# Working the last route of each expert layer before its slots, in a two-layer convolution and mixture-of-experts kernel

**Trace summary.** The page is one execution under the profiler, slowest core; times in us unless marked ns, Lnnn a source line. Parts: engine busy times, 40 slices in busy tenths (PEclk is TensorE's granted clock), DMA queues, the critical chain, the costliest instruction groups (busy, mean ns, idle before and its releaser), DMA issues.

```text
span 518.9 us, 11545 instructions
## 1 busy us (share of the span) xinstructions
PE 419.1 (81%) x3104; PEld 387.7 (75%) x3104; DVE 293.5 (57%) x1073; ACT 234.2 (45%) x505; POOL 307.2 (59%) x358
## 2 busy tenths in 40 slices
PE   5998596759897799999848577678789889999990
PEld 3586375759797799999717466668778789999990
DVE  5956886746632223336899578867675223333552
ACT  2875646247553345545434502304754343555550
POOL 6420576725777777776561104775477777777751
PEclk9999889789998999999978877779799898999995
DMA  7900012312213323356075000131221333333835
GB/s 238 342 16 1 1 51 61 81 52 63 74 52 93 110 81 104 106 159 236 32 262 149 1 1 31 47 95 52 78 70 51 87 101 84 103 101 109 285 138 172
DMA packets 40939, 51.47 MB, mean 99 GB/s; under 512 B 7888, under 2 KB 28752, under 8 KB 40752
## 3 DMA queue, kind: packets, MB, share of 16 engines
q1 hardware_dynamic: 32240, 32.90, 21.9%
q0 software_dynamic: 8640, 17.84, 10.1%
HBM read 28.79 MB, written 21.92 MB: 98 GB/s over the span
## 4 chain that ended last, share of the span: by engine, by line
PE 37%; DVE 34%; issue 8%; POOL 7%; DMA 5%; SPq 3%; ACT 3%; DVEq 2%; POOLq 0%
PE psum L978 14%; PE psum L992 14%; DVE stats L1109 5%; POOL slot_x L596 4%; POOL result L607 3%; DVEq L1428 2%; DVE w_tile L1431 2%; PE psum L965 2%; DVE x_sb L1214 2%; DVE xn L1144 2%; SPq L432 1%; SPq L431 1%; DMA result<-qkv 1%; DMA qkv<-slot_x 1%; PE psum L918 1%
## 5 line engine op out<-in xcount | busy, mean ns | idle before, releaser
L596 POOL DMA_INDIRECT slot_x<-xn,slot x128 | 126.9, 991 | 90.8 <-issue 32.8
L978 PE MATMUL psum<-xg_t,w_tile 128*128 128x128 f32 x1136 | 160.4, 287 | 21.9 <-DVE xg_t L1430 18.6
L607 POOL DMA_INDIRECT result<-qkv x142 | 139.0, 979 | 52.8 <-issue 29.3
L978 PEld LDWEIGHTS psum<-xg_t,w_tile 128*128 128x128 f32 x1136 | 145.9, 201 | 26.9 <-DVE xg_t L1430 25.4
L992 PE MATMUL psum<-w_sb,h_t 128*128 x1136 | 158.5, 285 | 2.1 <-ACT h_t L747 1.9
L992 PEld LDWEIGHTS psum<-w_sb,h_t 128*128 128x128 f32 x1136 | 145.8, 201 | 2.9 <-issue 2.6
L747 ACT ACTIVATE h_t<-psum 128x512 f32<-128x512 f32 x142 | 84.7, 596 | 132.6 <-PE psum L978 132.5
L1430 DVE COPY xg_t<-psum 128x128 f32<-128x128 f32 x142 | 41.4, 292 | 161.4 <-PE psum L965 141.6
L753 ACT ACTIVATE qkv<-psum,qkv 128x128 f32<-128x128 f32 x142 | 52.1, 367 | 50.3 <-PE psum L992 50.3
L1431 DVE COPY w_tile<-w_sb 128x512 f32 x142 | 62.5, 440 | 0.6 <-issue 0.6
L965 PE MATMUL psum<-ident,qkv 128*128 128x128 f32 x142 | 40.2, 284 | 13.7 <-DMA qkv<-slot_x 13.2
(11 more groups left out here) (225 smaller groups left out, 449.8 us busy)
## 6 DMA issues: line engine op xcount, KB each, us to landing
qkv<-slot_x SPq DMA_DIRECT2D x142, 65.0 KB, 1.9
qkv<-result SPq DMA_DIRECT2D x16, 512.0 KB, 4.8
w_sb<-in_L_ffn_W SPq DMA_DIRECT2D x2, 2048.0 KB, 11.4
result<-qkv POOLq DMA_INDIRECT x142, 2.4
slot_x<-xn,slot POOLq DMA_INDIRECT x128, 2.3
out<-x_sb SPq DMA_DIRECT2D x8, 256.0 KB, 4.1
slot_x<-empty SPq DMA_DIRECT2D x16, 65.0 KB
x_sb<-in_x SPq DMA_DIRECT2D x1, 1024.0 KB, 8.5
```

Source lines behind the costliest of these rows:

```text
L596: nc.gpsimd.indirect_dma_start(slot_x[l], bass.IndirectOffsetOnAxis(ap=slot[:, k, t:t + 1], axis=0), xn[:, t, :], None).then_inc(dispatche ...
L607: nc.gpsimd.indirect_dma_start(result[l], bass.IndirectOffsetOnAxis(ap=xg.bitcast(I32)[:, n % RING, AIM:AIM + 1], axis=0), y[:, n % RING, ...
L978: last = nc.tensor.matmul(bank[2 + o][:, t * P:(t + 1) * P], w1_tile[:, o, t * P:(t + 1) * P], xg_t[:, o, :], start=True, stop=True)
```

**Starting point.**

| what | value |
|---|---|
| median of 3 runs | 524.65 us (523.18 to 525.84) |
| the profiled execution | 520.64 us, its span 518.9 us |
| PE busy | 419.1 us (81%) |
| DVE busy | 293.5 us (57%) |
| ACT busy | 234.2 us (45%) |
| POOL busy | 307.2 us (59%) |
| slots of layer 0 | about 91 to 240 us |
| slots of layer 1 | about 340 to 508 us |
| dispatch DMA on POOL (L596), mean of one | 991 ns, and 0.30 us of issue ahead of it |
| statistics of one tile (L1109), mean of one | 279 ns, back to back about 0.2 us |
| end fills on SP (L432) | 168.0 to 176.2 us and 417.1 to 425.7 us, 8 each |
| PE busy, 152 to 165 us | 9.78 us of 13 |
| PE busy, 165 to 180 us | 11.54 us of 15 |
| PE busy, 407 to 430 us | 18.13 us of 23 |

**Reference program.**

```python
x = x + _L0_conv_ref(_ln_c(x), L0_conv_w_qkv, L0_conv_w_out, L0_conv_b_out)   # attention over channels
t = _to_tokens(x)                                                           # 16 * 256 tokens of 128 channels
t = t + _L0_ffn_ref(_ln_t(t), L0_ffn_Wr, L0_ffn_W1, L0_ffn_W2)
x = _from_tokens(t, x)
x = x + _L1_conv_ref(_ln_c(x), L1_conv_gamma, L1_conv_beta)                  # whitening
t = _to_tokens(x)
t = t + _L1_ffn_ref(_ln_t(t), L1_ffn_Wg, L1_ffn_W1, L1_ffn_W2)

# each ffn: 8 experts of 128 -> 512 -> 128, the best 2 for each token
router_logits = jnp.einsum('bsd,de->bse', x, Wg)
top_logits, top_idx = jax.lax.top_k(router_logits, TOP_K)
for e in range(E):
    h = jax.nn.silu(xt @ W1[e]) @ W2[e]          # layer 0: gelu, gates from a softmax over 8
    out = out + cw[:, e:e + 1] * h
```

**Modification.** The last route runs in one go ahead of slot 0: the generators on DVE and ACT become straight calls, and PE computes the ranks before it warms up and transposes the first slot. Only the schedules of levels 2 and 3 are still spread over the slots, one piece a slot. ACT normalises two blocks ahead of the slots and the others among them. The give-backs among the dispatches move: from ten in each of levels 2 and 3 to four in level 2 (its last four places) and sixteen in level 3. The last row of each expert is copied for the end fills as soon as the slots are found, with a semaphore of its own, and SP writes the fills where it opens level 2 (ahead of slot 25).

```diff
-END_FILL_AT = 33
-RANK_AT = 2
-LAST_ROUTE_ACT = 5
-GIVE_BACK_AMONG = (tuple(range(1, 16, 3)) + tuple(range(2, 16, 3)), tuple(range(1, 16, 3)) + tuple(range(2, 16, 3)))
+GIVE_BACK_AMONG = ((12, 13, 14, 15), tuple(range(16)))
 ...
             def fill_ends(l):
 
-                sp.wait_ge(scheduled, (l + 1) * LEVELS)
+                sp.wait_ge(ends_known, l + 1)
 ...
+                        if j == 2:
+                            fill_ends(l)
                         sp.wait_ge(scheduled, l * LEVELS + j + 1)
                         wait_dispatched(sp, l, j)
 ...
-                    if s == END_FILL_AT:
-                        fill_ends(l)
 ...
             def last_route(l):
 
-                for _ in range(LAST_ROUTE_ACT):
-                    yield
+                norm = NORMS["route", l][-1]
+                run(share_norm(norm, norm.blocks[0:1]))
                 gates(l, len(ROUTE_TILES[l]) - 1)
-                norm = NORMS["route", l][-1]
-                yield from share_norm(norm, norm.blocks)
+                run(share_norm(norm, norm.blocks[1:2]))
+                return share_norm(norm, norm.blocks[2:])
 ...
                 pe.wait_ge(experts_loaded[l], 32)
+                rank(l, len(ROUTE_TILES[l]) - 1)
                 keep_busy(WARM_BEFORE_SLOTS[l])
 ...
-                    if s == RANK_AT:
-                        rank(l, len(ROUTE_TILES[l]) - 1)
 ...
+                if first + n == TILES:
+                    nc.vector.tensor_copy(end_row[:], counts[0:1, :, n - 1]).then_inc(ends_known, 1)
 ...
-                yield from pick_experts(l, r)
-                for b in range(first // BLK, BLOCKS):
-                    if not l and b < BLOCKS - 1:
-                        continue
+                run(pick_experts(l, r))
+                for b in range(BLOCKS - 1 if l == 0 else first // BLK, BLOCKS):
                     tile_stats(slice(BLK * b, BLK * (b + 1)))
-                    yield
                 find_scale(slice(first, first + n), LN_T_EPS)
-                yield
                 find_gaps(l, r)
                 find_slots(l, r)
-                yield
                 find_gates(l, r)
-                yield
-                yield from schedule(l, 2)
-                yield from schedule(l, 3)
 ...
-                route, combining = last_route(l), combine_blocks(l, range(0, COMBINE[1][1]))
+                last_route(l)
+                levels, combining = itertools.chain(schedule(l, 2), schedule(l, 3)), combine_blocks(l, range(0, COMBINE[1][1]))
 ...
-                    next(route, None)
+                    next(levels, None)
```

More of the change, by code:

```diff
@@ L332, in metaformer_blocks @@
         scheduled = sem("scheduled")
+        ends_known = sem("ends_known")
         aimed = sem("aimed")
@@ L1343, in schedule @@
                     then(nc.vector.tensor_copy(edges[:, 3, :], ceil_rows[:, 3, :]))
-                    nc.vector.tensor_copy(end_row[:], counted)
                 yield
```

**Estimate beforehand.** PE was taken to limit the slot stage only once enough was dispatched and given back, with PE waiting for POOL before that. Gains of 5 us and 6 us, 11 us in all, took 524.65 to 513.5 us, range 507 to 520 us.

**Outcome.** The edit saved 3.4% of the run time.

The changed kernel took 506.6 us (median of 4 runs, 504.53 to 508.23) beside 524.05 us before (median of 4): a ratio of 0.9664, with a 95% interval of 0.9625 to 0.9704, so about 17.4 us faster. The profiled execution took 505.92 us with a span of 504.2 us, 14.7 us less than the span before. Over the 19 runs that were made later beside the experiments, the kernel before had a median of 524.35 us (521.08 to 527.84).

The account below looks back on a forecast made before the run.

Parts of the forecast that it names:

- The main cause: Before level 2's first dispatch: removing POOL's gaps of 13.50 and 10.53 us brings its second half 10 to 13 us earlier.
- The route in one go: Ahead of slot 0, both layers: 14 us with PE idle, slot 0 starting at about 105 us and 354 us.
- The way from slot 0 to slot 35 of layer 0: Layer 0's slots: slot 0 at about 105 us, slot 25 at about 160 us, slot 35 at 180 against 185.04 us.
- a slow start of PE's clock: First nine slots, which carry the schedules: 2 us more on top of about 2.5 us each.
- what POOL alone would allow: Slot stage, each layer: a gain of up to about 8 to 10 us if only POOL set it.
- Layer 1: Slot 25 at about 409 us, slot 34 at 426.5 against 432.26 us: 6 us gained.
- The strongest way to the other side: First dozen slots: PE at low clock, about 3.6 us each, 13 us lost a layer, about 535 us; chance of slower 0.06.

**Why the prediction of 513.5 us, 11 us faster, fell short of the 506.6 us measured.**

**The main cause was named rightly.** The change made the kernel 17.4 us faster (506.6 against 524.05 us, ratio 0.9664) because the last route, worked in one go, lets POOL start the dispatches of the third level at 107.25 us instead of 120.56 us in layer 0, and without the 10.53 us gap in layer 1. POOL needs 52 transfers, one every 1.27 us back to back, to send out the two last levels and give back the first twenty slots, and a slot's buffer is free only after the give-back twenty slots earlier. The last of these give-backs went out at 186.30 us before and at 175.47 us after. Before, that stream ran too late: slot 25 waited for the last dispatch of its level (153.62 us before, 132.15 us after), slot 33 for the load queue, which had first to wait for a give-back and then to write the end fills, and the two slots came 5.33 and 5.58 us after the ones before them. After, slots 25 to 63 of layer 0 come every 1.90 us without a stop. With the route in one go alone, the old places of the end fills and of the give-backs kept, the kernel took 507.86 us, all but 1.3 us of the gain. With these two parts alone and the route spread as before it took 523.31 us (ratio 0.9997). With the whole change but POOL held back to 121.72 us in layer 0, and to 377.26 us in layer 1, it took 530.73 us. In all four kernels in which POOL starts the third level late, slot 41 follows that start in 76.1 to 77.5 us in either layer; in the two in which it starts early, in 79.9 to 81.1 us, as PE is then the limit.

**The route in one go was priced at 14 us of idle PE in both layers.** It took 11.85 us in layer 0 and 15.29 us in layer 1. One price was put on two different amounts of work: layer 0 needs the statistics of 4 tiles in it, layer 1 those of 16 and four more instructions for the logits. Slot 0 of layer 0 so came at 103.7 us and not at 105 us. In layer 1 it came at 347.6 us, which is 357.1 us with layer 0's gain of 9.5 us put back, against 354 us foretold. Most of that difference is not the route: the 14 us were added to a slot 0 at 340 us, and the trace before has it at 342.86 us.

**The way from slot 0 to slot 35 of layer 0 was priced at 75 us and took 72.1 us.** This is the step that failed most. Slots 0 to 25 were put at 55 us and took 53.1 us (156.85 - 103.72): the first nine, with 2 us for a slow start of PE's clock, at 24.5 us where they took 23.5 us, and the next sixteen at 30.4 us where they took 29.6 us. Slots 25 to 35 were put at 20 us although ten slots at 1.90 us are 19.0 us, and took 18.96 us. Together with the 1.3 us at slot 0 these make 4.2 us: layer 0 gained 9.5 us where 5 us were foretold (the last 0.25 us is that the forecast compared with the slot's first up matmul, at 185.04 us, and not with DVE's copy, at 185.29 us). The prediction had also put what POOL alone would allow at 8 to 10 us a layer. Layer 0's gain lies there, but it was PE's pace that set it.

**Layer 1 came out near the forecast, in part by luck.** Its own gain was 5.2 us where 6 us were foretold. But its slot 0 came 3.1 us later than foretold, for the two reasons above, while slots 0 to 25 took 53.6 us and not 55 us, and the slots behind them were put a little too long as well. The misses went opposite ways.

**What is left.** The two traces differ by 14.7 us, the two medians by 17.4 us. Where the other 2.7 us lie is not shown. The kernel before varies from run to run ahead of the changed part: in three executions with the same code up to there, the first slot of layer 0 came at 91.95, 92.00 and 94.64 us. The execution with 94.64 us took 524.56 us, near the median of before, and the one with 92.00 us is the profiled one of before, 520.64 us: so 2.6 of the 3.9 us between these two lie ahead of slot 0, in code that the change does not touch. Whether that holds for the other executions no trace tells. The profiled execution before stands below the lowest of the 19 later runs, 521.08 us. So of the 6.9 us between forecast and result, 3.7 us are the mis-sized terms, 0.6 us the median of before itself (524.65 against 524.05 us), and 2.7 us (with rounding) are this difference, whose cause stays open. Without it the kernel would have come out inside the forecast range. The low end of the range, 507 us, was missed by 0.4 us, and the range left too little room for a pair of profiles that understated the difference of the medians.

**The strongest way to the other side did not happen.** It was that PE, after the idle time, stays at the low clock for a dozen slots and spends 3.6 us on each, for a time of about 535 us. (With 13 us lost and 5 to 6 us won a layer, as it was priced, the sum is nearer 540 us; 535 us comes out if the 2 us of the slow start are counted only once.) The windows of the changed kernel (the granted clock stands after POOL's column) show what PE did:

```profile
98.00:102.00 4.00, 0.00 (x0) 0.00 (x0) 3.62 (x17) 2.84 (x9) 3.19 (x5) 0.50 0.15 50
102.00:106.00 4.00, 1.76 (x8) 1.79 (x9) 2.28 (x11) 1.93 (x3) 2.94 (x4) 0.50 0.15 50
106.00:110.00 4.00, 3.75 (x22) 3.29 (x21) 3.07 (x14) 2.12 (x5) 3.09 (x4) 0.64 0.16 52
110.00:114.00 4.00, 3.28 (x27) 2.96 (x27) 2.64 (x12) 2.79 (x8) 3.09 (x4) 1.00 0.42 102
```

PE was at 0.50 (1.2 GHz) while it stood idle and in the first two slots, and at full clock from the 110 us row on. Slots 0 to 8 took 2.61 us each (127.25 - 103.72, over 9), and in that stretch DVE works the schedules of the two last levels between its copies.

**The end fills and the give-backs' places are not the gain, though the stops stood at them.** On the chain of the kernel before, the fills appear as the last thing ahead of slot 33:

```profile
163.81 2.34 DMA result<-qkv
...
168.01 0.37 SPq L432
...
175.84 0.33 SPq L432
...
176.94 2.30 DMA qkv<-slot_x
```

Moved away by themselves they gained nothing measurable (523.39 us, ratio 0.9992, 0.996 to 1.0023), because slots 36 to 40 then waited for their give-backs and came 2.8 to 3.5 us apart. A reader who prices a stop by its length alone takes 3.7 us a layer for that edit (5.58 - 1.90).

The row of a POOL transfer is not its landing: at 163.81 us POOL's own row lasts 0.97 us, the transfer in the chain 2.34 us. The Trainium skill says the same of DMAs issued by GpSimd in "Perfetto Trace Analysis", section "DMA Instruction — SWDGE (GPSIMD)": the end shown by the profiler is that of descriptor generation, not of the movement. This row agrees. So about 2.3 us have to be counted from the start of a give-back to the moment at which the load of the slot that it frees can start.

**What to carry to other kernels.**

When one engine feeds a ring and stands idle early for want of a small piece of work, pay for that work at once, even with idle time of the engine that bounds the kernel: here slot 0 came 12 to 14 us later in each layer, and the kernel still came out 17 us faster. Most of that price came back, since the slots no longer carried the work: in layer 0, 10.7 of 11.7 us by slot 24. The rest of the gain is the feeder's earlier start; with the start held back, nothing of it was left. Price such a trade by the feeder's whole stream (number of transfers times its pitch, from its first start) and compare it slot by slot with the consumer's pace; the stop that stands at one slot may only be where the queue shows. Price each layer from its own amount of work, and test a suspected stop by removing it alone.

**What the runs showed of the hardware.**

An idle PE pays twice. In the changed kernel with POOL held back, PE stood still for 8.30 us before slot 25, and its windows were:

```profile
158.00:162.00 4.00, 0.00 (x0) 0.00 (x0) 0.00 (x0) 0.00 (x0) 2.90 (x3) 0.83 0.38 112
162.00:166.00 4.00, 0.74 (x4) 0.74 (x5) 0.23 (x2) 0.00 (x0) 3.03 (x4) 0.50 0.41 102
166.00:170.00 4.00, 4.00 (x20) 4.00 (x20) 1.00 (x4) 0.96 (x2) 3.11 (x6) 0.50 0.40 103
170.00:174.00 4.00, 4.00 (x35) 4.00 (x34) 0.68 (x4) 1.71 (x4) 3.09 (x4) 0.89 0.28 83
174.00:178.00 4.00, 4.00 (x38) 4.00 (x37) 1.46 (x6) 2.14 (x5) 3.08 (x4) 1.00 0.34 97
```

The clock had fallen to 0.50 (1.2 GHz) by the time work came back: 20 matmuls in 4 us instead of the 38 at full clock in the last row. Slots 25 and 26 took 3.63 and 2.67 us instead of 1.90 us, about 2.5 us more on top of the stop. The stops at slots 25 and 33 of the kernel before, of 3.22 and 3.46 us of idle PE, had such tails too: slots 25, 26, 33 and 34 took 2.75, 2.79, 2.64 and 2.79 us, with a granted clock of 0.53 from 160 to 162 us and 0.50 from 182 to 184 us.

The route among the slots also cost table loads on ACT. The chain of the kernel before, in layer 0:

```profile
111.15 0.37 ACT qkv L753
111.53 1.28 ACT L730
112.83 0.31 ACT soft L730
```

The exponential of the gates fell between two activations of the slots, with a load of 1.28 us on the chain, and slot 6 came 6.18 us after slot 5. With the exponential ahead of the slots, ACT has four table loads instead of eight, 501 instructions instead of 505 and 4.3 us less busy time (229.9 against 234.2 us). In the changed kernel with POOL held back these four loads are gone too, and nothing of the gain is left, so they are not what the gain hangs on. The Trainium skill, "ScalarE: Activation LUTs", section "What ACT_TABLE_LOAD costs", gives about 1283 ns for the load and about 2.66 us with the drain for a switch. The trace agrees with the first figure; a drain does not show in these rows, where the load starts 0.01 us after the activation before it and the next activation 0.02 us after the load.
